# A graph network layer: a share of the row fetches moves to ScalarE and SyncE

## The diff under test

ScalarE brings one edge tile in every six rounds (rounds 17, 23, ..., 95) row by row, 5 of 8 parts of a round's rows after it has finished the gates of an older tile and 3 of 8 after its copy of the second group. SyncE brings one in every four (rounds 16, 20, ..., 96) instead of one in six, in two equal halves of each round; its last rows are issued in the round ahead of the one that uses them. Each of the two has two rooms and two index lists of its own. GpSimd leaves these tiles out.

```diff
-    SYNC_STEPS, SYNC_FIRST, SYNC_SHARE = (6,), EARLY + 9, (1, 2)
-    SYNC_PLACES = (7, 15, 11)
+    FETCH_STEPS, SYNC_STEPS = (6,), (4,)
+    FETCH_FIRST, SYNC_FIRST = EARLY + 6, EARLY + 5
+    FETCH_SHARE, SYNC_SHARE = (5, 3), (1, 1)
+    FETCH_PLACES, SYNC_PLACES = (15, 11, 7), (7, 15, 11)
...
-    def share_rows(rounds, share):
+    def share_rows(rounds, share, whole=False):
         shares, before = {}, EARLY + 1
         for m, target in enumerate(rounds):
-            places = [(r, half) for r in range(before, target + 1) for half in (0, 1)][1:-1]
+            places = [(r, half) for r in range(before, target + (not whole)) for half in (0, 1)]
+            places = places if whole else places[1:-1]
...
-    SYNC_SHARES = share_rows(SYNC_ROUNDS, SYNC_SHARE)
+    FETCH_SHARES = share_rows(FETCH_ROUNDS, FETCH_SHARE)
+    SYNC_SHARES = share_rows(SYNC_ROUNDS, SYNC_SHARE, True)
...
+        fetch_rooms = [rows[:, SPARE_SLOT, :], w_hh_rows[:, 2, :]]
...
-            places = (sync_place(r),) * sync_fetches(r)
+            places = (fetch_place(r),) * fetches(r) + (sync_place(r),) * sync_fetches(r)
...
+            def load_fetch_index(m):
+                row = row_of(FETCH_ROUNDS[m], fetch_place(FETCH_ROUNDS[m]))
+                sp.dma_start(fetch_index[0:1, m % 2, :], fetch_src[row:row + 1, :]).then_inc(fetch_index_in[m % 2], 16)
...
+                    if fetches(r - 1):
+                        m = FETCH_ROUNDS.index(r - 1) + 2
+                        if m < len(FETCH_ROUNDS):
+                            sp.wait_ge(tiles_done[2], r)
+                            load_fetch_index(m)
...
+            def fetch_rows(r, behind):
+
+                if (r, behind) not in FETCH_SHARES:
+                    return
+                m, begin, end = FETCH_SHARES[r, behind]
+                if begin == 0:
+                    act.wait_ge(fetch_index_in[m % 2], (m // 2 + 1) * 16)
+                    if m > 1:
+                        act.wait_ge(tiles_done[2], FETCH_ROUNDS[m - 2] + 1)
+                for a in range(begin, end, LOADED):
+                    _, numbers = nc.values_load_multi_w_load_instructions(
+                        fetch_index[0:1, m % 2, a:min(a + LOADED, end)], engines=[act.engine], min_val=0,
...
+                    for p, first in enumerate(numbers, a):
+                        act.dma_start(fetch_rooms[m % 2][p:p + 1, :].bitcast(U8),
+                                      x_bytes[ds(first, ROW_BYTES)].rearrange("(o n) -> o n", o=1)).then_inc(fetched[m % 2], 16)
+
             def packed_round(r):
 
                 finish_rz(r - LAG - 1)
                 copy_x_T(r - LAG)
                 finish_n(r - LAG - 1)
+                fetch_rows(r, 0)
                 for c in range(3):
                     act.wait_ge(tiles_done[c], r + 1)
                     if c == 0:
...
                     copy_sums(r, c)
                     if c == 1:
                         copy_loops(r)
+                        fetch_rows(r, 1)
...
-                    if k in apart:
+                    if k in apart and start + k == fetch_place(r):
+                        m = FETCH_ROUNDS.index(r)
+                        tile_rows = fetch_rooms[m % 2]
+                        pe.wait_ge(fetched[m % 2], (m // 2 + 1) * P * 16)
+                    elif k in apart:
                         m = SYNC_ROUNDS.index(r)
                         tile_rows = sync_rooms[m % 2]
                         pe.wait_ge(sync_fetched[m % 2], (m // 2 + 1) * P * 16)
```

More of the change, by code:

```diff
@@ L70, in gnn_kernel @@
     ROW_BYTES = 4 * P
-    SYNC_STEPS, SYNC_FIRST, SYNC_SHARE = (6,), EARLY + 9, (1, 2)
-    SYNC_PLACES = (7, 15, 11)
-    SYNC_SLOT = SYNC_PLACES[0] % ROW_TILES
+    FETCH_STEPS, SYNC_STEPS = (6,), (4,)
+    FETCH_FIRST, SYNC_FIRST = EARLY + 6, EARLY + 5
+    FETCH_SHARE, SYNC_SHARE = (5, 3), (1, 1)
+    FETCH_PLACES, SYNC_PLACES = (15, 11, 7), (7, 15, 11)
+    FETCH_SLOT, SYNC_SLOT = FETCH_PLACES[0] % ROW_TILES, SYNC_PLACES[0] % ROW_TILES
     def target_rounds(first, steps):
@@ L79, in target_rounds, with fetch_place @@
         return tuple(rounds)
+    FETCH_ROUNDS = target_rounds(FETCH_FIRST, FETCH_STEPS)
     SYNC_ROUNDS = target_rounds(SYNC_FIRST, SYNC_STEPS)
+    def fetch_place(r):
+        return FETCH_PLACES[(r - EARLY) % 3]
     def sync_place(r):
@@ L101, in share_rows @@
         return shares
-    SYNC_SHARES = share_rows(SYNC_ROUNDS, SYNC_SHARE)
+    FETCH_SHARES = share_rows(FETCH_ROUNDS, FETCH_SHARE)
+    SYNC_SHARES = share_rows(SYNC_ROUNDS, SYNC_SHARE, True)
     LOADED = 16
-    assert all((ROUND * o + place) % ROW_TILES == SYNC_SLOT for o, place in enumerate(SYNC_PLACES))
+    assert all((ROUND * o + place) % ROW_TILES == slot for places, slot in ((FETCH_PLACES, FETCH_SLOT), (SYNC_PLACES, SYNC_SLOT))
+               for o, place in enumerate(places))
     REACH = (P + SPAN + SAMPLE) // SAMPLE
@@ L254, in gnn_kernel @@
         x_bytes = x.rearrange("n d -> (n d)").bitcast(U8)
+        fetch_src = w_ih_rows[:, 0, :].bitcast(I32)
         sync_src = w_ih_rows[:, 1, :].bitcast(I32)
+        fetch_index = bias_part[0][0:1, :].bitcast(I32).rearrange("o (s e) -> o s e", e=P)
         sync_index = bias_part[1][0:1, :].bitcast(I32).rearrange("o (s e) -> o s e", e=P)
         sync_rooms = [w_hh_rows[:, 0, :], w_hh_rows[:, 1, :]]
+        fetch_rooms = [rows[:, SPARE_SLOT, :], w_hh_rows[:, 2, :]]
         def sets(name, cols, dt=F32):
@@ L353, in gnn_kernel @@
         fields_copied = sem("fields_copied")
-        sync_src_ready = sem("sync_src_ready")
+        fetch_src_ready = sem("fetch_src_ready")
+        fetch_index_in = [sem(f"fetch_index_in{s}") for s in range(2)]
+        fetched = [sem(f"fetched{s}") for s in range(2)]
         sync_index_in = [sem(f"sync_index_in{s}") for s in range(2)]
@@ L452, in sync_fetches, with fetches @@
             return isinstance(r, int) and r in SYNC_ROUNDS
+        def fetches(r):
+            return isinstance(r, int) and r in FETCH_ROUNDS
         def fetched_tiles(r, c):
-            places = (sync_place(r),) * sync_fetches(r)
+            places = (fetch_place(r),) * fetches(r) + (sync_place(r),) * sync_fetches(r)
             return [place - START[c] for place in places if START[c] <= place < START[c] + GROUPS[c]]
@@ L657, in _ @@
                     round_(r)
-                sp.wait_ge(sync_src_ready, 1)
+                sp.wait_ge(fetch_src_ready, 2)
                 sp.wait_ge(bias_in, PARTS * 16)
                 for m in range(2):
+                    load_fetch_index(m)
                     load_sync_index(m)
@@ L783, in _ @@
                     gather_packed(r)
-                pool.wait_ge(tiles_done[2], EARLY)
+                pool.wait_ge(tiles_done[2], FETCH_ROUNDS[-1] + 1)
                 gather(rows[:, SPARE_SLOT, :], src_T[:, SPARE_COL:SPARE_COL + 1], gathered_last[SPARE_SLOT])
@@ L933, in fields_as_floats @@
                         act.wait_ge(fields_ready, 1)
-                        nc.scalar.activation(sync_src[0:ROWS, :], src_words[:, SYNC_SLOT * P:(SYNC_SLOT + 1) * P], ACT.Copy,
-                                             scale=float(ROW_BYTES)).then_inc(sync_src_ready, 1)
+                        for to, slot in ((fetch_src, FETCH_SLOT), (sync_src, SYNC_SLOT)):
+                            nc.scalar.activation(to[0:ROWS, :], src_words[:, slot * P:(slot + 1) * P], ACT.Copy,
+                                                 scale=float(ROW_BYTES)).then_inc(fetch_src_ready, 1)
             def copy_field(n):
@@ L965, in round_ @@
                         copy_messages(r - LAG, (added, r))
+            def fetch_rows(r, behind):
[9 more added lines that the diff above has]
+                        fetch_index[0:1, m % 2, a:min(a + LOADED, end)], engines=[act.engine], min_val=0,
+                        max_val=(NODES - 1) * ROW_BYTES,
+                        skip_runtime_bounds_check_because="first bytes of rows, whose numbers the gathers take")
+                    for p, first in enumerate(numbers, a):
+                        act.dma_start(fetch_rooms[m % 2][p:p + 1, :].bitcast(U8),
+                                      x_bytes[ds(first, ROW_BYTES)].rearrange("(o n) -> o n", o=1)).then_inc(fetched[m % 2], 16)
             def packed_round(r):
```

## What the kernel has to compute

```python
all_msgs = jnp.einsum('nh,thd->ntd', h, message_W) + message_b
msg = all_msgs[src, edge_type]
messages = jax.ops.segment_sum(msg, dst, num_segments=num_nodes)
gi = messages @ gru_w_ih.T + gru_b_ih
gh = h @ gru_w_hh.T + gru_b_hh
i_r, i_z, i_n = jnp.split(gi, 3, axis=-1)
h_r, h_z, h_n = jnp.split(gh, 3, axis=-1)
r = jax.nn.sigmoid(i_r + h_r)
z = jax.nn.sigmoid(i_z + h_z)
n = jnp.tanh(i_n + r * h_n)
return (1.0 - z) * n + z * h
...
x = _layernorm(x + _L0_gnn_ref(x, edge_index, edge_type_8, ...), axis=-1)
```

## Where the time went without the edit

| | before |
|---|---|
| time, median of 3 runs | 2404.54 us (2403.6 to 2411.01) |
| profiled execution, its own time | 2399.96 us |
| span of the profile | 2398.2 us |
| TensorE granted clock, mean | 0.775 |
| TensorE matmul / weight load busy | 1440.8 us (60%) / 1065.4 us (44%) |
| VectorE busy | 1228.3 us (51%) |
| ScalarE busy | 595.1 us (25%) |
| GpSimd busy | 1489.3 us (62%) |
| rows brought by SyncE | 1664 DMAs of 0.5 KB |

### Its profile

How to read it: one execution, slowest core, us unless ns; L and a number is a source line. 1 busy time by engine, 2 the same in 40 slices (tenths; PEclk the granted TensorE clock), 3 DMA queues, 4 the chain that set the end, 5 groups by cost and what they waited for, 6 DMA issues and landing times.

```text
span 2398.2 us, 29842 instructions
## 1 busy us (share of the span) xinstructions
PE 1440.8 (60%) x6657; PEld 1065.4 (44%) x6657; DVE 1228.3 (51%) x4648; ACT 595.1 (25%) x1489; POOL 1489.3 (62%) x1579
## 2 busy tenths in 40 slices
PE   1566446665657565665656566666666666555666
PEld 0455434444445454444435344444444444444444
DVE  6477335555554454545545544545445455445546
ACT  1222412122222222222222212222222222222222
POOL 6456666666666666666666666666666666656661
PEclk9777767877777787778778786777787777878778
DMA  4111111112111212112121221111121211112110
GB/s 107 37 42 52 47 48 50 52 51 53 50 50 51 52 50 52 51 51 52 50 54 49 54 52 50 51 51 52 49 53 50 52 52 50 52 47 53 51 51 21
DMA packets 94490, 122.28 MB, mean 51 GB/s; under 512 B 39730, under 2 KB 68781, under 8 KB 94316
## 3 DMA queue, kind: packets, MB, share of 16 engines
q0 software_dynamic: 50144, 102.80, 16.5%
q1 hardware_dynamic: 43974, 17.56, 2.9%
q10 hardware_dynamic: 198, 0.00, 0.0%
HBM read 113.76 MB, written 6.40 MB: 50 GB/s over the span
## 4 chain that ended last, share of the span: by engine, by line
SPq 38%; issue 35%; PE 13%; another core or an unknown queue 7%; DVE 4%; ACT 2%; DMA 0%; DVEq 0%; ACTq 0%
SPq L630 26%; PE agg L1731 4%; PE msg L1758 4%; SPq L625 4%; SPq L596 4%; SPq L592 4%; PE gates L1797 1%; PE gates L1792 1%; ACT sums_room L809 1%; PE cnt L1694 1%; ACT agg L809 0%; PE msg L1760 0%; PE gates L1789 0%; PE cnt L1689 0%
## 5 line engine op out<-in xcount | busy, mean ns | idle before, releaser
L741 POOL DMA_INDIRECT rows<-in_x_dram,src_T x857 | 815.6, 952 | 479.5 <-issue 234.0
L741 POOL DMA_INDIRECT rows_other<-in_x_dram,src_T x675 | 638.9, 946 | 364.6 <-issue 182.2
L1758 PE MATMUL msg<-sums_room,w_type 128*128 128x320 f32 (+1 forms) x1552 | 483.5, 469 | 110.5 <-issue 63.6
L1758 PEld LDWEIGHTS msg<-sums_room,w_type 128*128 128x128 f32 x1552 | 324.2, 217 | 247.8 <-issue 114.5
L1265 DVE SCALAR_TENSOR_TENSOR sums_room<-turn,x_turned 128x128 f32<-128x128 f32 x696 | 145.8, 282 | 481.6 <-remote 358.0
L809 ACT ACTIVATE sums_room<-agg 128x512 f32<-128x512 f32 x293 | 173.7, 593 | 566.4 <-remote 463.4
L1731 PE MATMUL agg<-onehot,rows 128*128 128x128 f32 x1714 | 267.0, 310 | 74.0 <-issue 73.2
L1777 PE MATMUL turn<-loops,spread 1*128 1x128 bf16 x88 | 24.3, 277 | 469.5 <-issue 392.8
L1731 PEld LDWEIGHTS agg<-onehot,rows 128*128 128x128 f32 x1714 | 243.6, 220 | 84.1 <-issue 80.5
L1216 DVE TENSOR_TENSOR onehot<-code_T,codes 128x640 f32<-128x640 f32 (+1 forms) x294 | 245.1, 863 | 49.0 <-remote 29.6
L1731 PE MATMUL agg<-onehot,rows_other 128*128 128x128 f32 x1350 | 213.1, 314 | 33.6 <-issue 33.2
(11 more groups left out here) (217 smaller groups left out, 1469.4 us busy)
## 6 DMA issues: line engine op xcount, KB each, us to landing
w_hh_rows<-in_x_dram SPq DMA_DIRECT2D x1664, 0.5 KB
rows<-in_x_dram,src_T POOLq DMA_INDIRECT x857, 2.8
rows_other<-in_x_dram,src_T POOLq DMA_INDIRECT x675
x_ring<-in_x_dram SPq DMA_DIRECT2D x340, 16.0 KB
out_dram<-out_tile SPq DMA_DIRECT2D x340, 16.0 KB
x_ring<-in_x_dram SPq DMA_DIRECT2D x12, 64.0 KB
out_dram<-out_tile SPq DMA_DIRECT2D x12, 64.0 KB
work<-in_dst_dram SPq DMA_DIRECT2D x1, 609.4 KB
```

What stands on the lines that cost most here:

```text
L741: nc.gpsimd.indirect_dma_start(out=to, out_offset=None, in_=x[:, :], in_offset=bass.IndirectOffsetOnAxis(ap=index, axis=0),).then_inc(done ...
L1758: nc.tensor.matmul(msg[:, 0:cols], w_type[:, t, :], sums[:, t, 0:cols], start=t == 0, stop=False, skip_group_check=True)
```

## Measured

Slower: a run takes 11.1% more time than it did.

| | before | changed |
|---|---|---|
| time, median of 10 runs each | 2406.68 us | 2681.52 us (2652.23 to 2702.43) |
| ratio | | 1.1108, 95% interval 1.1068 to 1.1148 |
| profiled execution / its span | 2399.96 / 2398.2 us | 2675.71 / 2674.1 us |
| TensorE granted clock, mean | 0.775 | 0.731 |

The account below looks back on a forecast made before the run. SyncE's instruction stream was taken to pace the packed rounds. Its extra rows, 330 to 510 us, less gains of 27 and up to 74.5 us, gave +230 to +410, roughly halved for slack to +150: 2555 us, range 2385 to 2760.

Parts of the forecast that it names:

- SyncE's instruction stream paces the packed rounds: Packed rounds of 22.6 us: SyncE sets the pace, some 9 us late from bringing rows, GpSimd and TensorE close behind.
- SyncE gets 4.2 to 6.4 us more a round: SyncE's queue: 32 rows a round instead of 21.3, at 0.39 to 0.60 us each, ahead of its tile loads and stores.
- the gains: Set against SyncE's extra rows: some 27 us from 22 fewer gathers, up to 74.5 us from rows a round earlier.
- some slack: SyncE has slack in a part of the rounds, so roughly half of +230 to +410 us was taken: +150 us.
- the gross: SyncE's extra row time over about 80 rounds, before gains and slack: 330 to 510 us.
- two bursts of SyncE's: SyncE's rows in the profile before: 20 rows in 11.92 us, 0.60 us a row, at best 0.39.
- ScalarE's work leaves room for its rows: ScalarE: 21.3 rows, about 13 us a round, before copies TensorE waits for; 595.1 us of work leaves room, not much.
- 22 gathers fewer give 27 us: GpSimd: 35 fetched tiles instead of 13 save 22 gathers of about 0.95 us, with issue 1.25 us, some 27 us.
- rows a round earlier up to 74.5 us: TensorE's wait for the fetched rows: rows coming a round earlier save up to 74.5 us.
- The net: SyncE's extra rows less both gains: +230 to +410 us if SyncE had no slack at all.

Follow-up runs that it names:

- SyncE's part alone: The changed kernel without ScalarE's rows: GpSimd gathers those 14 tiles again, SyncE still brings one tile in four, a round ahead; 2570.7 us, ratio to before 1.0689.
- The lead alone: The kernel before with SyncE's last rows issued a round earlier, nothing else: one tile in six, shares 1 to 2; 2384.39 us, ratio 0.992.
- ScalarE's rows alone: The changed kernel with SyncE as in the kernel before (one tile in six, shares 1 to 2), ScalarE still bringing one in six; 2425.1 us, ratio 1.007.

## Afterwards

### Why the prediction was right in its direction and too small in its size

The main cause of the outcome: SyncE's queue sets the length of a round, and the change gives it 32 rows a round instead of 21.3. With half of SyncE's rows left out, and all else of the change kept, the kernel took 2376.29 us instead of 2681.52.

- *SyncE's instruction stream paces the packed rounds.* Right for the changed kernel: with SyncE's part of the change alone the chain of waits between 1000 and 1400 us holds only SyncE's queue and issue. For the kernel before it was half right. Its SyncE was nearly full, and no more: with no rows brought one by one at all the kernel took 2377.7 us, only 25 us less than before, though SyncE's loads and stores then waited over 1,200 us for the other engines.
- *SyncE gets 4.2 to 6.4 us more a round, 330 to 510 us, at 0.39 to 0.60 us a row; the gains and some slack take it down to +150 us.* The queue's rows grew from 1,276 to 1,566 us, 290 us, so the gross was too high. A row became cheaper, from 1,276 / 1664 = 0.77 to 1,566 / 2688 = 0.58 us, as more of them fell where GpSimd had started no gather in the 2.5 us before (906 rows instead of 139), and there a row takes 0.33 us instead of 0.89. The forecast took a row's cost from two bursts of SyncE's before the change; it depends on GpSimd.
- *ScalarE's work leaves room for its rows.* This is the step that failed: no time was charged for them, and they cost 111 us. With SyncE's part alone the kernel took 2570.7 us; with ScalarE's rows added it took 2681.52. With SyncE's old load they cost about 20 us (2425.1 us, ratio 1.007). ScalarE's own time did suffice. The loss shows in SyncE's queue: from SyncE's part alone to both, the SPq pieces of the timeline grew by 50 us for the same rows and by 50 us for the loads of x, nearly the 104 us between the two spans, while the waits of SyncE's loads and stores for other engines stayed at 35 to 37 us. Why its DMAs got slower isn't settled. One way is directly beside ScalarE's issuing: with two gathers just started, a row of SyncE took 0.98 us where ScalarE had started a row in the 1.5 us before (404 rows), 0.84 us where it hadn't (677), and 0.79 us in the kernel without ScalarE's rows (1102). The other is a shift of SyncE's DMAs to other moments, as ScalarE's copies of the sums stand 302.5 us, in 86 waits, behind its own issuing (9.8 us in 7 waits without its rows); but with SyncE's old load they stood 249.8 us at a cost of only 20 us. No run tells the two apart.
- *22 gathers fewer give 27 us, and rows a round earlier up to 74.5 us.* Neither came in full. The lead alone gave 20 us (2384.39 us, ratio 0.992); TensorE then waited longer for x (84.8 instead of 52.1 us). For 22 gathers fewer no gain was seen: GpSimd waited for TensorE instead, 373.4 us before one of its two buffers alone, where it had been 60.9 us.

So the direction came from the right engine, but the size owes something to luck. The net was halved for a slack that wasn't worked out, from a gross and from gains that were both too high; that SyncE's part alone, at 2570.7 us, lies so near the 2555 us forecast for both parts is no proof of the sum.

On the slow rows, the Trainium skill's page "DMA: Bandwidth & Descriptors", section "Issuing engines are not separate DMA queues", says that DMAs started by the scalar, sync or gpsimd engine run on the same 16 DMA engines and interleave whoever started them. The trace agrees in that the queues aren't independent: 16 rows of SyncE took 5.14 us beside an idle GpSimd and 11.43 us beside a gathering one. It doesn't show that the rows wait for the DMA engines: in three stretches of 100 us of the changed kernel these were busy for 18 to 19% of the time. The same section calls the sequencer's time to start a DMA "usually small relative to the DMA itself". How long a row's transfer takes no trace here tells; but it is the starting that counts in this case, as 32 rows at 0.58 us take 18.6 us of an average round of 26.4 us.

### What to carry to other kernels

An engine that only issues DMAs has no busy time on the page, and can still be the one that sets the pace: look at whether its queue in the timeline has gaps, and at who waits for its loads and stores, before giving it more. Price a row by what else is issuing: here 0.3 us with no gather just started, 0.9 us beside running gathers. Work taken off one engine of a balanced loop (35 tiles off GpSimd here) brought nothing, because the engines that took it over became the limit: SyncE's queue with all its rows, ScalarE's queue (34% of the chain of waits) when half of SyncE's rows were left out. And two costs can add up to more than their sum: 0.7% for ScalarE's rows alone, 6.9% for SyncE's part alone, 11.1% for both.

### What the runs showed of the hardware that was not expected

SyncE's issuing of small DMAs slows down about threefold while GpSimd's indirect gathers run, from 0.33 us a row with no gather started in the 2.5 us before to 0.89 us with two, and the cost comes in steps. In the changed kernel many single pieces of SyncE's queue in the chain last 0.70 us, one after the other, and some twice that, where the plain pace is 0.33 us for a whole row:

```profile
1602.20 0.71 SPq L648
1602.91 0.70 issue
1603.61 0.70 SPq L648
1604.31 0.70 issue
1605.01 0.70 SPq L648
```

With 3 gathers a round instead of about 16 most of these steps are gone: 114 steps of 0.64 to 0.76 us between the starts of SyncE's row instructions, instead of 765. That leaves open what passes the delay on: the gathers' instructions on GpSimd or their data (the DMA engines then moved 21 instead of 47 GB/s). The runs took both away together.
